# A graph network on one core: x stored without its turn in the gather stage, weights spread later, first-node sums on VectorE, edge weights in a PSUM bank

## What was changed

The gathered x is stored, but no longer turned and stored turned in the gather stage; its rows are loaded again beside the fifth hop and turned there, so TensorE has four more transposes and ScalarE one more copy for each group of the convolution. The turned buffers are four in place of three. The spreading of the weights waits until groups 9 and 14 of the gather stage, and the first dense loads wait until after group 14. The first node's sum is kept by VectorE, one 128x64 multiply-and-add for each column, and the TensorE matmuls for it go. `norm` lies in the PSUM bank that they used.

```diff
     first = sb(stack, "is_first_node", [P, C])
     final = sb(stack, "is_final_node", [P, C])
-    norm = sb(stack, "norm_of_edge", [P, C])
-    fnorm = sb(stack, "norm_of_first", [P, C])
     rcnt = sb(stack, "one_over_count", [P, C])
     mlast = sb(stack, "ends_inside", [P, C])
...
@@ -661,15 +659,17 @@
 
 
 
-    ring, of_first, weighted, sums = [], [], [], []
+    ring, weighted, sums, head_sum = [], [], [], []
 
     def stage_buffers(ctx):
         ring[:] = [sb(ctx, f"gathered{i}", [P, K8, XW]) for i in range(RING)]
-        of_first[:] = [sb(ctx, f"of_first{i}", [P, K8, D]) for i in range(2)]
         weighted[:] = [sb(ctx, f"weighted{i}", [P, K8, D]) for i in range(2)]
         sums[:] = [sb(ctx, f"sums{i}", [P, K8, D]) for i in range(3)]
-
-    heads_bank = PS[4]
+        head_sum[:] = [sb(ctx, "first_node_sum", [P, D])]
+
+
+
+    norm, carried_b = PS[4][:, 0:C], PS[4][:, C:C + D]
 
     def columns(tab, g, base=0):
...
             self.gathered = [sem(f"gathered{i}", 16 * n) for i, n in enumerate(in_slots(RING, tiles))]
-            self.fed, self.headed = sem("first_fed", NG), sem("first_added", NG)
+            self.headed = sem("first_added", T)
             self.weighed, self.summed = sem("weighed", NG if weight is not None else 0), sem("summed", T)
             self.carried, self.fixed = sem("carried", 1), sem("fixed", 1)
-            self.normed = sem("normed", 2 * NG if self.placed else 0)
+            self.normed = sem("normed", NG if self.placed else 0)
...
@@ -722,37 +722,21 @@
                 into = ring[g % RING][:, k, 0:XW if st.placed else D]
                 gather(e, st.table, st.index[:, t:t + 1], into, st.top).then_inc(st.gathered[g % RING].handle, 16)
 
-    def stage_tensor(e, st, g, before):
-
-        if g == 0 and before is not None:
-            e.wait_ge(*before.fixed(1))
-        n = tiles(g) * D
-        e.wait_ge(*st.fed(g + 1))
-        e.matmul(heads_bank[:, 0:n], ident[:], of_first[g % 2][:].rearrange("p k d -> p (k d)")[:, 0:n],
-                 start=g == 0, stop=False).then_inc(st.headed.handle, 1)
-
     def carry_tensor(e, st, s):
         e.wait_ge(*st.summed(T))
-        e.matmul(heads_bank[:, 0:D], link[:], s[:, K8 - 2, :], start=False, stop=True).then_inc(st.carried.handle, 1)
+        e.matmul(carried_b, link[:], s[:, K8 - 2, :], start=True, stop=True).then_inc(st.carried.handle, 1)
 
     def feed_vector(e, st, g, wd=None):
 
         n, c0 = tiles(g), g * K8
         cols = slice(c0, c0 + n)
         e.wait_ge(*st.gathered_of(g))
-        rows_ = st.rows_of(g)
         if st.placed:
             e.tensor_tensor(norm[:, cols], wd[:, cols], ring[g % RING][:, 0:n, 1], ALU.mult).then_inc(st.normed.handle, 1)
             e.tensor_copy(found[:, cols], ring[g % RING][:, 0:n, 0].bitcast(I32))
-            e.wait_ge(*st.normed(2 * g + 1))
-            e.tensor_tensor(fnorm[:, cols], norm[:, cols], first[:, cols], ALU.mult).then_inc(st.normed.handle, 1)
-            e.wait_ge(*st.normed(2 * g + 2))
-        if g >= 2:
-            e.wait_ge(*st.headed(g - 1))
-        f = first if st.weight is None else fnorm
-        e.tensor_tensor(of_first[g % 2][:, 0:n, :], rows_, over(f[:, cols], D), ALU.mult).then_inc(st.fed.handle, 1)
+            e.wait_ge(*st.normed(g + 1))
         if st.weight is not None:
-            e.tensor_tensor(weighted[g % 2][:, 0:n, :], rows_, over(st.weight[:, cols], D),
+            e.tensor_tensor(weighted[g % 2][:, 0:n, :], st.rows_of(g), over(st.weight[:, cols], D),
                             ALU.mult).then_inc(st.weighed.handle, 1)
 
     def sum_vector(e, st, g, k, s, s_before):
@@ -768,10 +752,20 @@
         b = s[:, k - 1, :] if k else s_before[:, K8 - 1, :]
         e.scalar_tensor_tensor(s[:, k, :], b, go[:, t:t + 1], m[:, k, :], ALU.mult, ALU.add).then_inc(st.summed.handle, 1)
 
+    def head_vector(e, st, t, row_):
+
+        h = head_sum[0][:]
+        e.wait_ge(*st.summed(t + 1))
+        if t == 0:
+            e.tensor_scalar(h, row_, flast[:, 0:1], None, ALU.mult).then_inc(st.headed.handle, 1)
+            return
+        e.wait_ge(*st.headed(t))
+        e.scalar_tensor_tensor(h, row_, flast[:, t:t + 1], h, ALU.mult, ALU.add).then_inc(st.headed.handle, 1)
+
     def fix_vector(e, st, s):
         e.wait_ge(*st.carried(1))
-        e.tensor_reduce(s[:, K8 - 1, :], heads_bank[:, :].rearrange("p (k d) -> p d k", d=D), AX.X,
-                        ALU.add).then_inc(st.fixed.handle, 1)
+        e.wait_ge(*st.headed(T))
+        e.tensor_tensor(s[:, K8 - 1, :], carried_b, head_sum[0][:], ALU.add).then_inc(st.fixed.handle, 1)
 
 
 
@@ -882,7 +876,13 @@
     def paced_sums(e, st, g, s, s_before, steps, lo, hi, fix=True):
         for k in range(tiles(g)):
             sum_vector(e, st, g, k, s, s_before)
+            if k:
+                head_vector(e, st, g * K8 + k - 1, s[:, k - 1, :])
+            elif g:
+                head_vector(e, st, g * K8 - 1, s_before[:, K8 - 1, :])
             steps.to(lo + (hi - lo) * (k + 1) // K8)
+        if g == NG - 1:
+            head_vector(e, st, T - 1, s[:, tiles(g) - 1, :])
         if g == NG - 1 and fix:
...
@@ -984,9 +981,10 @@
                 hops.append(Stage(hop[k - 1], RP - 1, found, norm, "hop"))
             top = Stage(hop[HOPS - 1], RP - 1, found, norm, "top")
             conv = {n: sem("conv_" + n, per * NG) for n, per in
-                    (("turned", 1), ("moved", 1), ("mult", 6), ("biased", 2), ("hidden", 2), ("product", 8), ("out_a", 4), ("out_v", 4))}
-            rows_turned, rows_moved = sem("rows_turned", HOPS * NG), sem("rows_moved", HOPS * NG)
-            rows_kept = [sem(f"rows_kept{i}", 16 * len(range(i, HOPS * NG, 3))) for i in range(3)]
+                    (("turned", 2), ("moved", 2), ("mult", 6), ("biased", 2), ("hidden", 2), ("product", 8), ("out_a", 4), ("out_v", 4))}
+            HN = (HOPS - 1) * NG
+            rows_turned, rows_moved = sem("rows_turned", HN), sem("rows_moved", HN)
+            rows_kept = [sem(f"rows_kept{i}", 16 * len(range(i, HN, 4))) for i in range(4)]
             cat_in = [sem(f"cat_loaded{i}", 16 * HOPS * n) for i, n in enumerate(in_slots(2, lambda g: 1))]
...
@@ -1020,8 +1018,6 @@
                 for g in range(NG):
                     i = g % RING
                     e.wait_ge(*xc_put[i](16 * (g // RING)))
-                    if g >= RING:
-                        e.wait_ge(*rows_turned(g - RING + 1))
                     for k in range(K8):
                         t = g * K8 + k
...
                 m.then_inc(rows_turned.handle, 1)
 
-            def xc_turn(e, g):
-                e.wait_ge(*xc_got[g % RING](16 * K8 * (g // RING + 1)))
-                rows_turn(e, 0, g, flat(ring[g % RING]))
-
             def hop_turn(e, st, n, g):
                 e.wait_ge(*st.ended(g))
                 rows_turn(e, n, g, sums[g % 3][:].rearrange("p k d -> p (k d)"))
...
@@ -1060,39 +1052,47 @@
             def rows_move(e, n, g):
                 u = n * NG + g
                 e.wait_ge(*rows_turned(u + 1))
-                e.wait_ge(*rows_kept[u % 3](16 * (u // 3)))
-                e.copy(turned_t[u % 3][:, :], PS[7][:, :]).then_inc(rows_moved.handle, 1)
+                e.wait_ge(*rows_kept[u % 4](16 * (u // 4)))
+                e.copy(turned_t[u % 4][:, :], PS[7][:, :]).then_inc(rows_moved.handle, 1)
 
             def rows_keep(e, n, g):
                 u = n * NG + g
                 e.wait_ge(*rows_moved(u + 1))
...
             Y_BANKS = (5, 6, 7)
 
-            def conv_turn(e, g):
-                e.wait_ge(*top.ended(g))
-                if g >= 2:
-                    e.wait_ge(*conv["moved"](g - 1))
-                two = sums[g % 3][:].rearrange("p k d -> p (k d)")
+            def conv_turn(e, g, i):
+
+                n = 2 * g + i
+                if i:
+                    e.wait_ge(*top.ended(g))
+                else:
+                    e.wait_ge(*cat_in[g % 2](16 * HOPS * (g // 2 + 1)))
+                if n >= 2:
+                    e.wait_ge(*conv["moved"](n - 1))
+                two = sums[g % 3][:].rearrange("p k d -> p (k d)") if i else cat[g % 2][:, 0, :]
                 for q in range(4):
-                    t = e.transpose(PS[g % 2][:, q * P:(q + 1) * P], two[:, q * P:(q + 1) * P], ident[:])
+                    t = e.transpose(PS[i][:, q * P:(q + 1) * P], two[:, q * P:(q + 1) * P], ident[:])
                 t.then_inc(conv["turned"].handle, 1)
 
             def conv_mult(e, g, m):
-                if m == 0:
-                    e.wait_ge(*cat_in[g % 2](16 * HOPS * (g // 2 + 1)))
-                    if g:
-                        e.wait_ge(*conv["biased"](2 * g))
-                if m == HOPS:
-                    e.wait_ge(*conv["moved"](g + 1))
-                rhs = turned_t[g % 3][:, :] if m == HOPS else cat[g % 2][:, m, :]
+
+                k = (1, 2, 3, 4, 0, 5)[m]
+                if m == 0 and g:
+                    e.wait_ge(*conv["biased"](2 * g))
+                if k in (0, HOPS):
```

(119 more changed lines are left out.)

## What the kernel has to compute

```python
def _tag_conv(x, row, col, norm, W, b):
    out = x @ W[0]
    h = x
    for k in range(1, K + 1):
        msg = h[row] * norm[:, None]
        h = jax.ops.segment_sum(msg, col, num_segments=N_NODES)
        out = out + h @ W[k]
    return out + b
...
h = leaky_relu(_tag_conv(x, row, col, norm, W0, b0), 0.01)
h = leaky_relu(_tag_conv(h, row, col, norm, W1, b1), 0.01)
...
x = _layernorm(x + _L0_gnn_ref(...))   # the two convolutions
x = _layernorm(x + _L1_gnn_ref(...))   # mean over sources, then attention
x = _layernorm(x + _L2_gnn_ref(...))   # mean over sources
x = _layernorm(x + _L3_gnn_ref(...))   # attention
```

## Where the time went without the edit

| | value |
|---|---|
| time, median of 3 (lowest to highest) | 12072.83 us (12064.83 to 12087.12) |
| profiled execution, its own time | 12110.53 us |
| span of the profile | 12108.8 us |
| GpSimd busy | 6949.0 us (57%) |
| TensorE busy | 6463.0 us (53%), 20437 matmuls |
| VectorE busy | 5628.2 us (46%), 12806 instructions |
| ScalarE busy | 3188.9 us (26%) |
| gathers of x by destination | 392, first at 18.2 us, last at 689.0 us |
| writes of places | 391, 721.3 us to 1242.4 us |
| first hop's gathers | 391, 1247.9 us to 2038.1 us |
| `of_first` product of VectorE (L753) | 686 ns, 490 weighted and 98 of the mean stages |
| matmul of `of_first` (L731) | 749 ns mean |

### Profiler output for the unedited kernel

The page is one execution under the profiler, slowest core; times in us unless marked ns, Lnnn a source line. Parts: engine busy times, 40 slices in busy tenths (PEclk is TensorE's granted clock), DMA queues, the critical chain, the costliest instruction groups (busy, mean ns, idle before and its releaser), DMA issues. The chain is left out here.

```text
span 12108.8 us, 80733 instructions
## 1 busy us (share of the span) xinstructions
PE 6463.0 (53%) x20437; PEld 3105.5 (26%) x20437; DVE 5628.2 (46%) x12806; ACT 3188.9 (26%) x5396; POOL 6949.0 (57%) x6659
## 2 busy tenths in 40 slices
PE   2531555554545597455545441179776775640176
PEld 1210223232322343222222220034222332320033
DVE  2210345443444454444545457623334994440487
ACT  1220323232322222222222210024333553220044
POOL 4667265656666564666565767666463003657466
PEclk9765777776777798777767665589898897775588
DMA  3620123221222464222222222212121442222243
GB/s 98 183 87 9 46 89 93 67 85 59 79 67 75 139 230 161 69 74 73 78 70 79 65 80 75 63 53 60 47 62 42 149 144 72 64 57 49 65 137 109
DMA packets 974573, 1029.31 MB, mean 85 GB/s; under 512 B 531012, under 2 KB 585014, under 8 KB 961562
## 3 DMA queue, kind: packets, MB, share of 16 engines
q1 hardware_dynamic: 761242, 893.63, 22.5%
q0 software_dynamic: 212864, 130.53, 5.4%
HBM read 491.86 MB, written 609.12 MB: 91 GB/s over the span
## 5 line engine op out<-in xcount | busy, mean ns | idle before, releaser
L710 POOL DMA_INDIRECT gathered<-hop,place_of_source x1564 | 1636.6, 1046 | 944.1 <-issue 467.5
L710 POOL DMA_INDIRECT gathered<-u,place_of_source x1564 | 1662.5, 1063 | 836.1 <-issue 472.8
L769 DVE SCALAR_TENSOR_TENSOR sums<-sums,same_as_before,weighted 128x64 f32<-128x64 f32 x3900 | 1109.3, 284 | 200.9 <-issue 29.7
L710 POOL DMA_INDIRECT gathered<-x,row_of_source x782 | 815.0, 1042 | 541.1 <-issue 233.2
L731 PE MATMUL bank<-of_first,ident 128*128 128x512 f32 (+1 forms) x1176 | 777.3, 749 | 628.1 <-DVE of_first L753 535.1
L482 PE MATMUL bank<-dense_tmp,mean 128*128 128x512 f32 x980 | 629.8, 742 | 635.8 <-ACT dense_tmp L491 256.2
L443 DVE COPY dense_out<-bank 128x512 f32<-128x512 f32 x294 | 202.6, 689 | 1004.9 <-remote 743.4
L710 POOL DMA_INDIRECT gathered<-x_with_place,src_index x391 | 404.5, 1034 | 391.8 <-DVE weighted L755 268.0
L2204 POOL DMA_INDIRECT out_dram<-lane_out,node_to_write x392 | 415.5, 1060 | 328.9 <-ACT lane_out L2125 206.1
L710 POOL DMA_INDIRECT pair<-h_sage,row_of_source x391 | 405.7, 1038 | 332.5 <-issue 140.0
L710 POOL DMA_INDIRECT gathered<-y,place_of_source x391 | 411.7, 1053 | 282.1 <-issue 116.7
(11 more groups left out here) (450 smaller groups left out, 15755.6 us busy)
## 6 DMA issues: line engine op xcount, KB each, us to landing
head_sums<-head_sums SPq DMA_DIRECT2D x98, 1024.0 KB
y<-conv_out SPq DMA_DIRECT2D x294, 256.0 KB
turned<-rows_turned SPq DMA_DIRECT2D x245, 256.0 KB
cat<-turned SPq DMA_DIRECT2D x245, 256.0 KB
conv_out<-y SPq DMA_DIRECT2D x245, 256.0 KB
hop<-sums SPq DMA_DIRECT2D x196, 256.0 KB
u<-conv_out SPq DMA_DIRECT2D x196, 256.0 KB
lane_raw<-x SPq DMA_DIRECT2D x196, 256.0 KB
```

Of the source, the lines that this page charges most:

```text
L710: return e.indirect_dma_start(out=into, out_offset=None, in_=tab, in_offset=bass.IndirectOffsetOnAxis(ap=index, axis=0), bounds_check=top, ...
L769: e.scalar_tensor_tensor(s[:, k, :], b, go[:, t:t + 1], m[:, k, :], ALU.mult, ALU.add).then_inc(st.summed.handle, 1)
```

## Forecast, written ahead of the run

No engine alone was taken to bound the twelve gather stages. The terms -45 +45 +25 -37 -10 summed to about -22 us, giving 12,050 us, range 11,900 to 12,240.

## Timing with the edit

The kernel now needs 1.4% more time.

The kernel after takes 12228.66 us (median of 6, 12216.18 to 12247.4) and the one before 12064.5 us in the same series: ratio 1.0135, 95% interval 1.0122 to 1.0148, so 164 us or 1.35% slower. The profiled execution took 12251.69 us, with a span of 12250.0 us, 141 us longer than that of before.

What follows compares the result with a forecast made beforehand.

Steps and rivals of the forecast that it cites:

- the start: Gathers of x up to the first hop: TensorE wait removed, later dense blocks made up; net about 45 us gained.
- the first mean stage: First mean stage, TensorE taken as the busiest engine: about 49 x 0.75, 37 us gained.
- the nine stages of the hops and upward hops: Nine stages of 49 groups: VectorE's extra work mostly falls into idle time; 0.1 us a group, 45 us lost.
- the last upward stage: Last upward stage: VectorE busy 351 of 500 us, gathers already close to their own pace; 25 us lost.
- The step that failed: Gathers of x: the change takes away the 126.5 us lost to the turns on TensorE.
- The next step: Before the first hop: making up 3.5 later dense blocks of about 12 us takes about 80 us.
- The smaller last reductions: Last reductions, made smaller by the change: about 10 us gained.
- The way to the other side: Hops: VectorE's order sets the pace, 0.5 us a group in 441 groups, 220 us, ending at 12,230 us; slower had chance 0.41.

## Afterwards

### Why the prediction was wrong

**The main cause.** The first node's sums as 128x64 steps of VectorE cost the time. Put alone into the kernel before (with the edge weights in the bank, as in the change) they made it 1.0147 of it (1.0116 to 1.0177), as much as the whole change (1.0135); with the sums back on TensorE, the edge weights back in SBUF and the rest of the change kept the ratio was 1.0027 (1.0009 to 1.0045). With the edge weights in SBUF it was 1.0116 with the sums on VectorE and, on another chip, 0.9953 with no such sums on any engine. The prediction gave a gain of 22 us in all and the kernel lost 164 us. By the traces the start missed its forecast by 74 us, the first mean stage by 60 us, the nine stages of the hops and upward hops by 19 us and the last upward stage by 11 us. Where the size was near, in the hops, two wrong terms offset each other.

**The start: a gain of 45 us was forecast, and the first hop's first sum came 29 us later.** The step that failed took the whole wait of the gathers for TensorE's turns, 126.5 us, as won. That wait went, but the gathers then waited 110.7 us for the stores of the gathered x, where they had waited 0.3 us before; their last one started 47 us earlier, at 642 in place of 689 us. The next step held in kind: the dense blocks that now start later had to be made up before the first hop. It was put at 80 us, from 12 us a block for which no row was given, and GpSimd's wait for them grew by 55 us, from 183 to 238 us. A wait ahead of the writes of places, for the rows placed in x, grew by another 21 us, from 31 to 52 us. The wait for the stores and the wait for the dense blocks are bound together through SyncE. When the dense blocks, still held back until group 14, then caught up two slots a group, the wait for them was 185 us again and the first sum came at 1498 us, but the last gather of x then started at 686 us and the ratio was 1.0132. The change without the sums left 0.27%, 32 us, and its first sum came 33 us later than with the old start on the same chip.

**The first mean stage: 37 us gained was forecast, 23 us lost was measured.** The step took TensorE as its limit and a matmul taken away as time won. It priced one matmul of 0.75 us a group, where the row that it read had 86 records in the time of about 43 groups, two for each and 1.3 us of busy time together. So more went than it said, 57 us of matmuls of first-node rows in this stage. But TensorE's busy time fell only from 629 to 603 us: its granted clock, a mean over times at 1.2 and at 2.4 GHz, fell from 0.91 to 0.86 once it had less to do, and the other matmuls took longer. Before and after, the matmul of the attention weights in that stage:

```profile
L849 PE MATMUL bank<-lane_z,attz 128*4 128x512 f32 x364 | 168.5, 606 | 13.3 <-issue 10.0 <-ACT lane_z L866 2.5
```

```profile
L843 PE MATMUL bank<-lane_z,attz 128*4 128x512 f32 x364 | 187.4, 662 | 28.9 <-issue 27.8
```

The Trainium skill, "TensorE: Matmul & The Clock Gate", in its part on the clock gate, says that the gate follows how busy TensorE has been, with 1.2 and 2.4 GHz as its two rates; the trace agrees, with 606 ns against 662 ns for the same matmul. The clock is not the cause of the total: with a matmul put back into every group and the sums still on VectorE the clock of this stage was 0.90 and the ratio 1.0114, against 1.0116 without it. In this stage itself some 10 us may be its price: with no first-node sums at all and a clock of 0.86 it took 722 us, 713 us if scaled to the chip on which it took 702 us with the sums on TensorE and a clock of 0.93, an estimate by the kernel before on both. The larger part of the loss is VectorE's: in this stage a gather buffer is free only when its group is summed, and GpSimd waited 169 us for that where it had waited 122 us.

**The hops and upward stages: 45 us lost was forecast for nine of them, 64 us was measured, and the nearness is luck.** The prediction priced a first-node sum at its length in the trace, 284 ns, and so gave VectorE 1.6 us more work a group, some 900 us, most of which was to fall into its idle time. That came to three times too much: VectorE's instructions overlap, a laced pair of sums starts every 0.39 us where single sums start every 0.31 us, a sum keeps VectorE busy for 142 ns more, and it was busy only 306 us longer in all. A smooth group of the last upward stage is 0.1 us longer and no more. What grew beside it was idle time ahead of the sums: slow stretches, in many of which VectorE starts an instruction only every 1.3 to 1.5 us, whether it is narrow or wide. Their slow steps held 27 us of idle time ahead of sums before and 476 us after. In the slowest of them a sum of 0.2 us loses over a microsecond, and there are twice as many sums. GpSimd then waits longer for free gather buffers: 61 us more in the second to fifth hops, 49 us in the upward stages. In every kernel with the sums on VectorE that idle time was 240 us or more and in every one without them 85 us or less. What makes the stretches is open; nothing in the trace is named as what releases most of them, and no run keeps the sums without them, so their share in the 64 us is not shown. The prediction had no such term.

It also put the turn of x beside the fifth hop at nothing, four transposes and a copy more for each group. The fifth hop lost 22 us. On another chip, in one execution of each, it took 715 us with only the sums on VectorE, 714 us with only the new turn, and 723 and 724 us with both, so about 9 us are the turn's.

**The last upward stage: 25 us lost was forecast, 36 us was measured.** VectorE was busy 440 of 603 us in it before and 461 of 639 us after. Most of the loss is idle time again: slow steps ahead of sums held 15 us of it before and 68 us after. How long this stage takes follows them more than the work. Four kernels on one chip took 574, 597, 626 and 639 us with 5, 38, 61 and 79 us of them, and only the first of these has the sums on TensorE. On another chip the stage took 620 us with no first-node sums at all and 70 us of them, and 611 us with the sums on VectorE and 59 us of them. Without that idle time all six lie at 550 to 569 us. That speaks against the prediction's reason, more work for a busy engine. With the edge weights in the bank it took 626 to 640 us in three kernels, with them in SBUF and the sums on VectorE 597 and 611 us. A cost of the bank is possible, 0.19% of the total by the two ratios, but their intervals overlap; it stays open.

**The smaller last reductions: 10 us gained was forecast, about 8 us was measured.** The step that adds the carried part fell from 691 to 224 ns in each stage, and the stretches from it to the next stage's first sum, ten of them up to the first mean stage, are 8 us shorter in all.

**The way to the other side.** The prediction named VectorE's order setting the pace at 0.5 us a group in the nine stages, 12,230 us. The total is that and so is the direction, but the size in the hops is not: the nine stages lost 0.15 us a group, 64 us in 441 groups, where it gave them 220 us. The start and the first mean stage, 134 us worse than forecast, brought the total near.

### What to carry to other kernels

Work moved from one half-idle engine to another is no gain by itself: ask which of the two releases the buffers that the gathering engine waits for. Here VectorE's extra instructions reached the end though it was busy for only 46% of the time. Price a narrow instruction by the distance of its starts, not by its length; here that alone would have forecast a larger gain still, as it leaves out that the idle time between instructions grew too. Count a wait that is removed only up to the next wait behind it, here the store of the same buffer from a queue that other work keeps busy. Here TensorE's granted clock fell when matmuls were taken away, so they were worth less than their own time, but one put back only for the clock did not pay.

### What the runs showed of the hardware

A VectorE multiply-and-add of 128x64 f32 is shown as 280 ns and a product of 128x512 as 686 ns, but laced independent sums start 0.20 us apart and independent products 0.60 us apart. An estimate from these starts, across the two kinds of instruction, is (0.60 - 0.20) / 448 = 0.9 ns for each element of a row, which leaves about 0.14 us for an instruction of either width. The Trainium skill, "VectorE: DVE Perf Modes", in its section on the TRN2 errata, says that small tiles pay such a fixed cost each and a large one only once; these rows agree.

The slow stretches were not expected. Over up to 40 us most VectorE instructions of 0.28 or 0.69 us start 1.3 to 1.5 us after the one before them, while GpSimd's gathers go on every 1.30 us without a gap. From 7430 to 7450 us VectorE started 16 instructions and GpSimd 17 gathers, with the DMA share at 0.05. All but 17 of some 520 slow steps of the change began within 1.4 us of the start of a gather, where of its other sums three in ten did not. That speaks against crowded transfers and ties the steps to GpSimd's gathers, but no run tests it. Whether VectorE waits there for something that GpSimd holds, or for its own instructions to arrive, was not tried. They are in every kernel, 34 steps before and 527 after, and their cause was not found.

The granted clock fell wherever matmuls left: 0.72 to 0.66 in the upward stages and 0.78 to 0.70 in the second mean stage, on one chip, between the change with the sums on TensorE and with them on VectorE, the edge weights in SBUF in both. While the places were written (695.9 to 1217.1 us after) the dense blocks hardly moved on: from 795 us on VectorE did 4 to 8 us of work in 100 us. It did 7 us in the next 100 us too, when GpSimd gathered again, and 52 us only from 1400 us on, when GpSimd waited. What slowed them was not tried.
